# Graph layer with routed experts on one core: the last tile's statistics ahead of placing and scattering tiles 20 to 22, and maxima for the tiles of a batch only

### Which function is being tuned?

```python
def _sage_conv(x, edge_index, W_l, W_r, b):
    src, dst = (edge_index[0], edge_index[1])
    msgs = x[src]
    agg_sum = jax.ops.segment_sum(msgs, dst, num_segments=x.shape[0])
    deg = jax.ops.segment_sum(jnp.ones((edge_index.shape[1],), x.dtype), dst, num_segments=x.shape[0])
    agg = agg_sum / jnp.maximum(deg, 1.0)[:, None]
    return agg @ W_l + x @ W_r + b

def _moe(tokens, router_w, w1, b1, w2, b2):
    logits = tokens @ router_w.T
    probs = jax.nn.softmax(logits, axis=-1)
    rw, re = jax.lax.top_k(probs, 2)
    rw = rw / jnp.maximum(rw.sum(-1, keepdims=True), 1e-12)
    combine = jnp.zeros((N, E), tokens.dtype).at[jnp.arange(N)[:, None], re].set(rw)
    out = tokens
    for e in range(E):
        h = jax.nn.gelu(tokens @ w1[e] + b1[e], approximate=False)
        out = out + combine[:, e:e + 1] * (h @ w2[e] + b2[e])
    return out

ln = _layernorm(x)
x = x + _sage_conv(relu(_sage_conv(ln, edges, W1_l, W1_r, b1)), edges, W2_l, W2_r, b2)
x = x + _moe(_layernorm(x), router_w, w1, b1, w2, b2)
```

### What does the change do?

VectorE's function for a tile is cut in two: `x2_and_var` (sum, mean, variance) and `norm_and_sum` (normalisation, residual sum). For tile 24 `place(5)` stands between the two instead of ahead of both. GpSimd scatters only tile 19 ahead of tile 24's power, and tile 20 behind it. `choose` takes maxima and their indices for the tiles that a batch has, which is three instead of four for batch 5 and two instead of four for batch 6; nothing else in `choose` changes.

```diff
--- before.py
+++ after.py
@@ -593,11 +593,10 @@
             for t in range(NT):
                 if t == NT - 1:
                     scatter(*to_scatter[t - BATCH - 1])
-                    scatter(*to_scatter[t - BATCH])
                 root(t)
                 if BATCH + 1 <= t < NT - 1:
                     scatter(*to_scatter[t - BATCH - 1])
-            for t, j in to_scatter[NT - BATCH:]:
+            for t, j in to_scatter[NT - BATCH - 1:]:
                 scatter(t, j)
 
             pool.wait_ge(S["table"], 1)
@@ -957,9 +956,9 @@
 
             dve.sem_inc(S["sums_free"], 1)
 
-            def x2_and_norm(t):
-
-                s, k, alone = (t + 2) % SUMS, t % KEPT, t == 0
+            def x2_and_var(t):
+
+                s, alone = (t + 2) % SUMS, t == 0
 
                 dve.wait_ge(S["z_in"], 16 * (t + 1 + NT))
                 dve.wait_ge(S["x_in"], 16 * (t + 1))
@@ -981,6 +980,9 @@
                 link(v.bn_aggr(stat[:, 6:8], stat[:, 0:6]))
                 v.tensor_scalar(stat[:, 9:10], stat[:, 7:8], EPS, None, ALU.add).then_inc(S["var_in"], 1)
 
+            def norm_and_sum(t):
+
+                k, alone = t % KEPT, t == 0
                 dve.wait_ge(S["tok_free"], t + 1)
                 dve.wait_ge(S["rstd_in"], t + 1)
                 v.tensor_scalar(tok[k][:, 0:D], zt[:, :], stat[:, 6:7], stat[:, 8:9], ALU.subtract, ALU.mult
@@ -1001,12 +1003,12 @@
                               ).then_inc(S["logits_in"], 1)
                 dve.wait_ge(S["logits_in"], j + 1)
                 dve.sem_inc(S["held"], 1)
-                for q in range(BATCH):
+                for q in range(IN_BATCH[j]):
                     last = v.max(mx[:, q, :], lg[:, q, :])
                 link(last)
                 v.tensor_tensor(less, mx, mx[:, :, 0:1].to_broadcast((P, BATCH, NE)), ALU.subtract
                                 ).then_inc(S["top"], 1)
-                for q in range(BATCH):
+                for q in range(IN_BATCH[j]):
                     last = v.max_index(mix[:, q, :], mx[:, q, :], lg[:, q, :])
                 link(last)
                 link(v.tensor_copy(pick, mix[:, :, 0:TOPK]))
@@ -1055,9 +1057,10 @@
                 v.tensor_copy(slots[:, FIRST_OF[j] * TOPK:(FIRST_OF[j] + BATCH) * TOPK], slot_f).then_inc(S["slots"], 1)
 
             for t in range(NT):
+                x2_and_var(t)
                 if t == NT - 1:
                     place(NB - 2)
-                x2_and_norm(t)
+                norm_and_sum(t)
                 j = t // BATCH
                 if t % BATCH == 0 and 0 < j < NB - 1:
                     choose(j - 1)
```

### Where does the old version spend its time?

How to read it: one execution, slowest core, us unless ns; L and a number is a source line. 1 busy time by engine, 2 the same in 40 slices (tenths; PEclk the granted TensorE clock), 3 DMA queues, 4 the chain that set the end, 5 groups by cost and what they waited for, 6 DMA issues and landing times.

```text
span 621.3 us, 11268 instructions
## 1 busy us (share of the span) xinstructions
PE 557.1 (90%) x3021; PEld 331.3 (53%) x3022; DVE 351.8 (57%) x1200; ACT 223.1 (36%) x422; POOL 182.1 (29%) x181
## 2 busy tenths in 40 slices
PE   5999989999999999999999999999930999999991
PEld 3444545555555555554454544544510788887870
DVE  5987656676677667652457576676676133323320
ACT  5666834444444444341001000000000355555551
POOL 4840000000000000000310533534362076667784
PEclk9999999999999999999999999999965799999997
DMA  8421201111110111114621346533326499889992
GB/s 263 134 72 51 89 16 51 52 43 35 52 51 29 50 52 43 34 52 103 205 77 61 121 154 185 170 115 121 97 98 206 133 182 192 165 180 186 178 185 30
DMA packets 70327, 67.01 MB, mean 108 GB/s; under 512 B 11633, under 2 KB 68318, under 8 KB 70286
## 3 DMA queue, kind: packets, MB, share of 16 engines
q1 hardware_dynamic: 53406, 50.61, 27.4%
q0 software_dynamic: 11200, 14.40, 12.2%
q10 hardware_dynamic: 5680, 1.49, 1.1%
HBM read 38.11 MB, written 29.30 MB: 109 GB/s over the span
## 4 chain that ended last, share of the span: by engine, by line
PE 58%; issue 13%; DVE 10%; DMA 7%; POOL 6%; SPq 3%; ACT 1%; POOLq 0%; DVEq 0%; ACTq 0%
PE bank L1256 21%; PE counts_ps L643 6%; PE bank L1246 6%; PE bank L1171 6%; PE counts_ps L1398 6%; DMA adj<-in_L_ffn_w 4%; PE counts_ps L1256 4%; POOL xs_dram L577 3%; PE bank L1409 3%; POOL stat L570 2%; PE counts_ps L1389 2%; DMA y<-y_dram 1%; SPq L474 1%; PE bank L1239 1%; PE bank L1161 1%
## 5 line engine op out<-in xcount | busy, mean ns | idle before, releaser
L1256 PE MATMUL bank<-y,adj 128*128 128x512 f16 x625 | 154.7, 379 | 0.4 <-ACT zt L1464 0.4
L1256 PE MATMUL counts_ps<-y,adj 128*128 128x512 f16 x625 | 144.5, 379 | 1.9 <-DMA y<-y_dram 1.9
L616 POOL DMA_INDIRECT out<-adj x56 | 86.9, 1551 | 52.5 <-ACT adj L1597 27.4
L650 ACT ACTIVATE adj<-counts_ps 128x1000 f32 (+1 forms) x80 | 80.2, 1005 | 61.1 <-PE counts_ps L643 61.1
L1256 PEld LDWEIGHTS counts_ps<-y,adj 128*128 128x128 f16 x625 | 60.6, 101 | 64.7 <-DMA y<-y_dram 3.8
L1256 PEld LDWEIGHTS bank<-y,adj 128*128 128x128 f16 x625 | 57.9, 97 | 59.5 <-issue 13.7
L553 POOL IOTA onehots<- 128x8 int32 x1 | 0.1, 143 | 231.9 <-PE counts_ps L643 231.9
L1398 PE MATMUL counts_ps<-adj 128*128 128x256 f32 x240 | 60.3, 395 | 3.9 <-DMA adj<-in_L_ffn_w 3.6
L1561 ACT ACTIVATE rows<-bank 128x256 f32<-128x256 f32 x25 | 9.6, 383 | 130.3 <-PE bank L1330 119.1
L643 PEld LDWEIGHTS counts_ps<-onehots 125*128 125x128 f16 x640 | 41.0, 98 | 27.1 <-ACT adj L650 10.9
L629 DVE TENSOR_TENSOR onehots<-iota,lo_t 125x1024 f16<-125x1024 f16 x80 | 54.7, 683 | 0.2
(11 more groups left out here) (233 smaller groups left out, 621.9 us busy)
## 6 DMA issues: line engine op xcount, KB each, us to landing
adj<-in_L_ffn_w SPq DMA_DIRECT2D x38, 256.0 KB
adj<-xs_dram SPq DMA_DIRECT2D x31, 264.0 KB
rows<-z_dram SPq DMA_DIRECT2D x49, 128.0 KB
z_dram<-zt SPq DMA_DIRECT2D x36, 128.0 KB, 1.7
rows<-in_x SPq DMA_DIRECT2D x24, 128.0 KB
out<-yo SPq DMA_DIRECT2D x24, 128.0 KB
y_dram<-yo SPq DMA_DIRECT2D x23, 128.0 KB, 1.7
y<-y_dram SPq DMA_DIRECT2D x4, 640.0 KB, 6.6
```

What stands on the lines that cost most here:

```text
L616: g.indirect_dma_start(out, bass.IndirectOffsetOnAxis(ap=ids[u][:, h:h + 1], axis=0), ye[u][:, h, :], None, bounds_check=N - 1, oob_is_err ...
L650: nc.scalar.activation(adj[:, :, bass.ds(at, GW * WD)].rearrange("p b (h d) -> p b h d", d=WD), counts_ps[:, 2 * (group % 2):2 * (group % ...
L1256: last = te.matmul(to, adj[:, b, t * P:(t + 1) * P], y[:, b, :], start=(b == 0), stop=(b == NT - 1))
```

### How fast was the old version?

| what | before |
|---|---|
| median of 3 runs | 623.7 us (623.62 to 624.03) |
| span of the profiled execution | 621.3 us |
| TensorE matmul busy | 557.1 us (90%) |
| VectorE busy | 351.8 us (57%) |
| ScalarE busy | 223.1 us (36%) |
| GpSimd busy | 182.1 us (29%) |
| chain that ended last | PE 58%, issue 13%, DVE 10%, DMA 7%, POOL 6% |

### What was predicted before the run?

The prediction took one chain to set the time, with no engine full. Gains of 1.3 and 0.45 us sum to 1.75 us, from 623.7 to about 621.9 us, range 620.8 to 623.1 us.

### What happened to the run time?

Run time stayed within half a per cent, down by 0.30%.

| what | before | after |
|---|---|---|
| median of 6 runs | 623.66 us (623.06 to 624.30) | 621.61 us (620.73 to 623.04) |
| ratio, 95% interval | | 0.9970 (0.9959 to 0.9981) |
| span of the profiled execution | 621.3 us | 619.7 us |
| TensorE matmul busy | 557.1 us | 556.4 us |
| VectorE busy | 351.8 us | 350.6 us |

The kernel is 2.05 us faster, by the interval 1.2 to 2.6 us. In the two profiled executions the part before GpSimd's power for tile 23 (the variance raised to -1/2, ahead of everything that was changed) does not run equally long: that power starts at 449.31 us before and at 449.72 us after.

The account below looks back on a forecast made before the run.

Parts of the forecast that it names:

- The normalisation 1.3 us earlier: Tile 24 on VectorE: normalisation starts at about 458.9 instead of 460.23, with the sum before the placing and power beside it.
- 0.45 us for fewer maxima and index searches: VectorE's choosing: two fewer maxima of 0.09 us and two fewer index searches of about 0.14 us save 0.45 us more.
- The last slots were to come 1.75 us earlier: End of the last placing: slots come about 1.75 us earlier, and with them the padding and the last scatters.
- GpSimd has 0.4 us to spare: Scatters of tiles 20 to 22 wait 2.4 us longer; of 4.5 us idle about 0.4 us is left, just not late.
- The last scatter's landing moves as a whole: Before the expert loop's first load: the landing, 4.55 us beside the padding writes, shifts as a whole, the loop behind it too.
- The strongest way to the other side: Delayed scatters land among the padding writes and GpSimd stands once for 4.55 us: 626.1 us; slower was given 0.05.

### Why was the prediction right, and where its steps missed?

**Main cause of the gain.** The last tile's normalisation, on which choosing, prefix, last slots and padding all hang, comes earlier, because VectorE sums the tile ahead of placing batch 5 and GpSimd takes its power ahead of scattering tile 20; and two choosings are shorter. Counted from GpSimd's power for tile 23, which stands ahead of all that was changed, the normalisation starts at 9.17 us instead of 10.92, the last slots are written at 17.23 instead of 19.35, and the first load of the expert loop is issued at 27.26 instead of 28.88 us. So 1.62 us of gain stand in the profiles at that load.

The time fell by 2.05 us (1.2 to 2.6 by the interval). Behind the first load the loop ran 133.66 us to its last scatter-add's start, against 134.04 before, but over all eight kernels, with the same loop, this stretch lasted 132.0 to 134.0 us. So the last 0.4 us cannot be given to a cause. The changed kernel with GpSimd's waits for landings taken away, whose first load comes at the same time, measured 0.9988 (0.9975 to 1.0002) against the kernel before, and the changed kernel 0.9970 (0.9959 to 0.9981). The profiles' 1.62 us would be 0.9974, inside the one interval and just outside the other: the times show a gain, and its size is taken from the profiles.

**The normalisation 1.3 us earlier: right, and two engines were needed for it.** With the new order alone it came 1.47 us earlier. Neither half does that: with only GpSimd's order changed (power ahead of tile 20's scatters) it came 0.62 us earlier and the kernel took the same time as before (ratio 0.9999); with only VectorE's order changed (sum ahead of the placing) it came 2.38 us later and the kernel was 2.1 us slower, because the power stood behind a scatter that waited for the later placing. What held the power before was tile 20's second scatter alone; the forecast named tile 19's too, and those had ended at 454.91 us, 3.9 us before the variance was there.

**0.45 us for fewer maxima and index searches: right for the last batch, incomplete as a term.** From normalisation to last slots it took 8.43 us before and 8.06 us after, 0.37 us less. The forecast left out batch 5, whose choosing of three tiles instead of four stands ahead of tile 24's sum on VectorE; with the shorter maxima alone the normalisation came 0.30 us earlier and the last slots 0.71 us. The last slots were to come 1.75 us earlier by the forecast and came 2.12 us earlier.

**GpSimd has 0.4 us to spare, so the delayed scatters of tiles 20 to 22 are just not late: right for GpSimd's own work, wrong in what was concluded.** A wait of 0.83 us for a landing ahead of tile 22 used the spare time up, yet tile 23's first scatter started 18.27 us behind tile 23's power, and at 18.23 with the waits for landings taken away. What the forecast did not have is a second such wait, 0.97 us ahead of tile 24, so that the last scatter started 1.29 us earlier than before and not 2.12 like the slots. But this wait was not the price either. With the waits taken away the last scatter started 0.82 us sooner and the first load stayed, at 27.28 us.

**The last scatter's landing moves as a whole: wrong, and here lies the price.** The forecast took it that no engine is full in this part. The 16 DMA engines are, and could be seen to be in the kernel before. This is the view of busy times by stretch for that kernel, from behind the padding's start to ahead of the load (busy time of each engine, granted TensorE clock, share of the DMA engines' time, GB/s):

```profile
470.00:477.00 7.00, 0.00 (x0) 0.00 (x0) 6.08 (x23) 0.00 (x0) 3.49 (x4) 0.50 1.03 347
```

The DMA share is 1.03, where 1.00 is 16 engines busy all the time. So what ends ahead of the expert loop is not a landing of fixed length but the drain of everything that is being written to the token buffer from the padding's start on. In the kernel before, tiles 20 to 22 had been scattered before the padding, and the load came 9.70 us behind the first padding write. In the changed kernel tile 22's second scatter starts at 466.73, with the padding at 466.77, and its bytes land with the padding: 10.21 us. Eight kernels were measured, seven of them with the usual amount of padding. In the four of these where tile 22's last scatter starts less than 0.8 us ahead of the padding the load came 10.18 to 10.24 us behind the padding, in the three others 9.70 to 9.80 us. The last scatter's start does not make this difference: it lies 4.94 to 4.95 us behind the padding's start in those three, and 4.92 and 4.96 us in two of the four. One scatter is 128 rows of 1056 bytes, 0.135 MB; one or two of them at 343 GB/s are 0.4 to 0.8 us. With 1.08 MB more padding in the changed kernel the load came 3.38 us later, against 3.15 us by that rate, and the last landing stretched from 4.23 to 6.97 us. The longer drain took 0.5 us of the 2.12 us back, which leaves the 1.62 us. When only GpSimd's order was changed, it was 0.54 us longer and the padding started 0.46 us earlier, so that the load came 0.08 us later than before.

This agrees with the Trainium skill, "DMA: Bandwidth & Descriptors", section "Issuing engines are not separate DMA queues", by which DMAs of ScalarE, SyncE and GpSimd all run on the same 16 engines and interleave: 1.08 MB more of padding, issued from SyncE and ScalarE, lengthened the landing of GpSimd's last scatter by 2.7 us here.

**The strongest way to the other side** was one stop of 4.55 us of GpSimd for a landing among the padding writes. The stop came, 0.97 us long, and cost nothing at the load.

That the total came so near the forecast is in part luck: the slots came 0.37 us earlier than forecast, most of it batch 5's choosing, which was left out, and the drain, which the forecast did not have, took 0.5 us, so that 1.62 us stand at the load where 1.75 were forecast.

### What carries over to other kernels?

Where two engines hand one small value back and forth, look at both instruction streams: one half of the reorder here (GpSimd's) gave nothing in time and the other (VectorE's) made the kernel 2.1 us slower. Before a landing is shifted as a whole, read the DMA share of its stretch: if the engines are full, its end is set by the bytes outstanding since they became full, and starting one transfer sooner moved nothing here: 0.82 us sooner, and the load at 27.28 instead of 27.26 us. Work that is pushed later is free only if it still ends before such a stretch begins; tile 22's scatters did not, and cost 0.5 us.

### What did the runs show of the hardware that was not expected?

The landing of a 0.135 MB scatter was 2.44 us before the padding, and that of the last scatter 4.2 to 5.1 us beside the usual padding. But one long landing stood also where the DMA engines were less than half busy. With only GpSimd's order changed (tile 24's power ahead of tile 20's scatters) the chain of waits shows both kinds; the second made GpSimd wait 1.85 us ahead of tile 22, and so pushed that tile's scatters up to the padding:

```profile
451.63 2.44 DMA xs_dram<-w,onehots
...
461.25 4.45 DMA xs_dram<-onehots
```

In the stretch from 461 to 466 us, in which that landing lies, the DMA engines' share was 0.40 in that kernel. Why the landing took 4.45 us is open; no run here isolates it.
